# Three banks for the units, scores by single heads, and another order of steps

## What was changed

The units take three banks in place of two, named in the list of units, which also has a half (0 or 1) of the step for each. Scores and exponentials go by single heads, in three banks in place of two pairs of banks. The copies of the maxima move from ScalarE to VectorE. The steps of all engines stand in another order. Cut from the diff: semaphore counts that follow from it, and the set-up of the gate in the first iterations, which takes other banks.

```diff
@@ -50,18 +50,18 @@
 UNITS = [
-    (0, "vv1", 3), (0, "pv3", 4),
-    (1, "mt1", 3), (1, "tr0", 4),
-    (2, "tr1", 4), (2, "qk0", 0),
-    (3, "at", 4),
-    (4, "pv0", 3), (4, "op0", 4),
-    (5, "op1", 4), (5, "mt0", 2),
-    (6, "pv1", 3), (6, "ps", 5), (6, "qk1", 0),
-    (7, "vv0", 2), (7, "pv2", 3),
+    (0, 0, "vv0", 3, 0), (0, 1, "vv1", 3, 1),
+    (1, 0, "mt1", 3, 2), (1, 1, "pv3", 4, 0),
+    (2, 0, "qk0", 0, 1), (2, 1, "tr0", 4, 2),
+    (3, 0, "tr1", 4, 0), (3, 1, "pv0", 3, 2),
+    (4, 0, "mt0", 2, 0), (4, 1, "qk1", 0, 2),
+    (5, 0, "at", 4, 1), (5, 1, "pv1", 3, 0),
+    (6, 0, "op0", 4, 1), (6, 1, "op1", 4, 2),
+    (7, 0, "ps", 5, 0), (7, 1, "pv2", 3, 1),
 ]
-NAMES = [u[1] for u in UNITS]
-LAG = {u[1]: u[2] for u in UNITS}
-BANK = {name: n % 2 for n, name in enumerate(NAMES)}
+NAMES = [u[2] for u in UNITS]
+LAG = {u[2]: u[3] for u in UNITS}
+BANK = {u[2]: u[4] for u in UNITS}
 TAKEN_IN = {name: 2 if name[:2] in ("vv", "op") else 1 for name in NAMES}
 MAXLAG = 6
...
@@ -206,6 +206,7 @@
         banks = ([ps_score[:, a, n:n + 2, :].rearrange("p t d -> p (t d)") for a in range(2) for n in (0, 2)]
                  + [ps_max[:, a].rearrange("p t d -> p (t d)") for a in range(2)] + [ps_unit[:, a] for a in range(2)])
+        UNIT_BANKS = (6, 7, 3)
         sums = [banks[n // 2][:, n % 2 * D:(n % 2 + 1) * D] for n in range(SUMS)]
         def summed(t):
             return x1[:, t, 0:D] if t in BY_VECTOR else sums[t % SUMS]
...
@@ -257,7 +258,7 @@
         s_out = sem("out_written")
         def unit(name, dt=F32):
-            bank = ps_unit[:, BANK[name], :]
+            bank = banks[UNIT_BANKS[BANK[name]]]
             return bank if dt == F32 else bank.bitcast(dt)
         def wait_bank(pe, i, name):
...
@@ -275,6 +276,9 @@
                         else:
                             pe.wait_ge(emptied[other], TAKEN_IN[other] * (b + 1))
                     return
+
+        def score_bank(b, head):
+            return banks[(H * b + head) % 3]
         def is_filled(engine, b, name):
             engine.wait_ge(filled[name], b + 1)
...
@@ -474,26 +478,26 @@
             pool.wait_ge(s_setup_pool, 4)
             pool.wait_ge(s_rot, 16)
             for i in range(ITERATIONS):
-                if runs(i, 1):
-                    split(i - 1, 0)
+                if runs(i, 5):
+                    scale_and_shift(i - 5)
+                if runs(i, 1) and i - 1 not in BY_DVE:
+                    split(i - 1, 1)
                 if i == 2:
                     pool.wait_ge(s_const, 16)
                     pool.tensor_copy(x1[:, :, D], c("answer")).then_inc(s_setup_pool, 1)
                     pool.tensor_copy(running16[:, 0], c("first")).then_inc(s_running, 1)
                 if runs(i, 4):
                     residual(i - 4)
-                if runs(i, 1) and i - 1 not in BY_DVE:
-                    split(i - 1, 1)
                 if runs(i, 6):
                     place_rows(i - 6, 0)
-                if runs(i, 6):
-                    place_rows(i - 6, 1)
                 if runs(i, 0):
                     turn(i, 0)
                 if runs(i, 5):
                     running_sums(i - 5)
-                if runs(i, 4):
-                    scale_and_shift(i - 4)
+                if runs(i, 6):
+                    place_rows(i - 6, 1)
+                if runs(i, 0):
+                    split(i, 0)
                 if runs(i, 0) and i not in BY_DVE:
                     turn(i, 1)
...
@@ -521,14 +525,16 @@
                 is_filled(act, b, name)
                 nc.scalar.copy(dst, src).then_inc(emptied[name], 1)
-            def exp(b, pair):
-                slot = pair % 4
-                act.wait_ge(s_score, 8 * b + pair + 1)
-                if pair >= 4:
+            def exp(b, head):
+                pair = head // 2
+                act.wait_ge(s_score, H * b + head + 1)
+                if head % 2 == 0 and pair >= 4:
                     act.wait_ge(filled[f"pv{(pair - 4) // 2}"], b + 1)
-                elif b >= 1:
+                elif head % 2 == 0 and b >= 1:
                     act.wait_ge(filled[f"pv{(pair + 4) // 2}"], b)
-                nc.scalar.activation(probs[:, slot], ps_score[:, pair % 2], ACT.Exp, scale=SCALE).then_inc(s_exp, 1)
+                nc.scalar.activation(probs[:, pair % 4, 2 * (head % 2):2 * (head % 2) + 2],
+                                     score_bank(b, head).rearrange("p (k t) -> p k t", k=ST), ACT.Exp, scale=SCALE
+                                     ).then_inc(s_exp, 1)
             def exchange(b, j):
...
@@ -546,11 +552,6 @@
                     act.wait_ge(s_stack[(b - 2) % 3], 16 * STACK_DMAS * ((b - 2) // 3 + 1))
                 two = slice(2 * j, 2 * j + 2)
                 nc.scalar.copy(planes[:, b % 2, two, 0], rope_a[:, two]).then_inc(s_high[j], 1)
-
-            def maxima_twice(b, g):
-                act.wait_ge(s_red, 16 * b + 8 * g + 8)
-                nc.scalar.copy(max_twice[:, :, g].rearrange("p t (l h) -> p t l h", l=2),
-                               negmax[:, :, g].unsqueeze(2).to_broadcast([P, ST, 2, 8])).then_inc(s_twice, 1)
             def maxima_high(b, g):
                 is_filled(act, b, f"mt{g}")
...
@@ -601,57 +602,59 @@
             for i in range(ITERATIONS):
                 for step in range(8):
-                    if step == 4 and runs(i, 3):
-                        pv_out(i - 3, 0)
-                    elif step == 6:
-                        if runs(i, 2):
-                            maxima_rows(i - 2, 0)
-                        if runs(i, 3):
-                            pv_out(i - 3, 1)
+                    if step == 2 and runs(i, 4):
+                        pv_out(i - 4, 3)
+                    elif step == 5 and runs(i, 2):
+                        maxima_high(i - 2, 0)
                     if runs(i, 3):
-                        exp(i - 3, step)
+                        exp(i - 3, 2 * step)
                     if step == 0:
-                        if runs(i, 3):
-                            maxima_twice(i - 3, 1)
-                            v_out(i - 3, 1)
                         if runs(i, 4):
-                            pv_out(i - 4, 3)
-                        if runs(i, 5):
-                            exp_of_logits(i - 5)
-                    elif step == 1:
-                        if runs(i, 3):
-                            maxima_high(i - 3, 1)
+                            pv_out(i - 4, 2)
                         if runs(i, 1):
                             high_plane(i - 1, 1)
                             if i - 1 in BY_ACT:
                                 stack_plane(act, i - 1, 1, 0)
+                    elif step == 1:
+                        if runs(i, 3):
+                            v_out(i - 3, 1)
+                            maxima_high(i - 3, 1)
+                    elif step == 4:
+                        if runs(i, 3):
+                            pv_out(i - 3, 0)
+                    elif step == 5:
+                        if runs(i, 0):
+                            high_plane(i, 0)
+                    elif step == 6:
+                        if runs(i, 3):
+                            pv_out(i - 3, 1)
+                        if runs(i, 2):
+                            maxima_rows(i - 2, 0)
+                    if runs(i, 3):
+                        exp(i - 3, 2 * step + 1)
+                    if step == 0:
+                        if runs(i, 3):
+                            v_out(i - 3, 0)
+                    elif step == 1:
                         if runs(i, 5):
-                            normalise(i - 5)
+                            exp_of_logits(i - 5)
                     elif step == 2:
                         if runs(i, 3):
                             maxima_rows(i - 3, 1)
+                        if runs(i, 5):
+                            normalise(i - 5)
+                    elif step == 3:
                         if runs(i, 0):
                             exchange(i, 0)
-                    elif step == 3:
-                        if runs(i, 4):
-                            turned_out(i - 4, "at", attnT[:])
                     elif step == 4:
-                        if runs(i, 2):
-                            maxima_twice(i - 2, 0)
                         if runs(i, 5):
                             first_expert(i - 5)
                     elif step == 5:
-                        if runs(i, 2):
-                            maxima_high(i - 2, 0)
-                    elif step == 7:
+                        if runs(i, 4):
+                            turned_out(i - 4, "at", attnT[:])
+                    elif step == 6:
                         if runs(i, 0):
                             exchange(i, 1)
-                        if runs(i, 2):
-                            v_out(i - 2, 0)
-                        if runs(i, 0):
-                            high_plane(i, 0)
-                        if runs(i, 3):
```

(128 more changed lines are left out.)

## The program it belongs to

```python
q, k, v = x @ q_w.T + q_b, x @ k_w.T + k_b, x @ v_w.T + v_b      # x: 16 x 256 x 256, 16 heads of 16
q, k = apply_rope(q), apply_rope(k)
probs = softmax(einsum('bhqd,bhkd->bhqk', q, k) / sqrt(16))
a = einsum('bhqk,bhkd->bhqd', probs, v)                          # heads side by side
x = layernorm(x + a @ out_w.T + out_b)
p = sigmoid(x @ gate_w.T); the best 2 of 16 experts, weights normalised
x = layernorm(x + sum of w_e * (silu(x @ gate_e) * (x @ up_e)) @ down_e)
```

## Where the time went without the edit

| what | before |
|---|---|
| median of three runs | 627.48 us |
| the profiled execution's own time, its span | 629.67 us, 627.9 us |
| busy share PE, DVE, ACT, POOL | 85%, 61%, 53%, 60% |
| from 104 to 400 us: busy PE, DVE, ACT, POOL | 265.05, 210.66, 192.51, 211.85 us of 296.00 |
| granted TensorE clock, 30 to 104 us, 104 to 400 us | 0.94, 1.00 |
| from 460 to 600 us: busy PE | 134.69 us of 140.00 |
| exponentials of a pair of heads (ACT) | 1.02 us each, 128 of them |

### Its profile

How to read it: one execution, slowest core, us unless ns; L and a number is a source line. 1 busy time by engine, 2 the same in 40 slices (tenths; PEclk the granted TensorE clock), 3 DMA queues, 4 the chain that set the end, 5 groups by cost and what they waited for, 6 DMA issues and landing times.

```text
span 627.9 us, 13545 instructions
## 1 busy us (share of the span) xinstructions
PE 534.3 (85%) x3803; PEld 394.3 (63%) x3803; DVE 386.1 (61%) x1155; ACT 335.9 (53%) x769; POOL 379.8 (60%) x471
## 2 busy tenths in 40 slices
PE   7688889889889889889898898843699999999792
PEld 6555656656656566566566555522588888887582
DVE  3667468677677677676686687443255555555362
ACT  2106566657657657657657666740355555542053
POOL 7516637668768768768768771464155555656153
PEclk9679999999999999999999999996799999999797
DMA  9623344454454354354343354116355555553983
GB/s 297 190 74 91 92 125 115 120 171 129 135 141 129 101 143 118 106 148 118 88 135 102 83 151 158 52 44 179 107 162 162 166 161 164 164 162 107 337 333 134
DMA packets 97864, 89.42 MB, mean 142 GB/s; under 512 B 8608, under 2 KB 88224, under 8 KB 97408
## 3 DMA queue, kind: packets, MB, share of 16 engines
q1 hardware_dynamic: 88464, 67.62, 36.9%
q0 software_dynamic: 6864, 18.82, 10.1%
q10 hardware_dynamic: 2464, 2.11, 1.3%
HBM read 40.08 MB, written 27.10 MB: 107 GB/s over the span
## 4 chain that ended last, share of the span: by engine, by line
PE 62%; DVE 15%; issue 7%; SPq 4%; DMA 4%; ACT 3%; POOL 3%; ACTq 2%; POOLq 0%; DVEq 0%
PE ps_score L1171 11%; PE ps_unit L1034 8%; PE ps_unit L1055 7%; DVE negmax L731 6%; PE ps_max L1019 5%; PE ps_unit L1185 5%; PE ps_score L1007 5%; PE ps_unit L1072 4%; DVE rope_a L739 3%; PE ps_score L1163 3%; PE ps_unit L1039 3%; SPq L308 2%; PE ps_score L1198 2%; DVE mT L749 2%; PE ps_max L1179 1%
## 5 line engine op out<-in xcount | busy, mean ns | idle before, releaser
L731 DVE TENSOR_REDUCE negmax<-ps_max 128x2 f32<-128x512 f32 x256 | 172.3, 683 | 87.2 <-PE ps_max L1019 85.5
L531 ACT ACTIVATE probs<-ps_score 128x1024 f32<-128x1024 f32 x128 | 130.2, 1021 | 23.9 <-PE ps_score L1007 21.0
L505 POOL DMA_INDIRECT ys_dram<-planes,answer_i x79 | 75.7, 959 | 71.3 <-issue 47.1
L1019 PE MATMUL ps_max<-stacks 96*128 96x256 bf16 x512 | 99.0, 275 | 10.0 <-DVE negmax L731 8.9
L430 POOL TENSOR_TENSOR rope_b<-rope_b,cst 128x512 f32<-128x512 f32 x30 | 38.3, 1278 | 77.6 <-ACT rope_b L540 77.4
L1055 PE MATMUL ps_unit<-probs,V 128*32 128x256 f32 x1024 | 68.5, 385 | 18.1 <-ACT rope_b L540 16.9
L1171 PE MATMUL ps_score<-wgu,V 128*128 x316 | 82.2, 383 | 0.0
L1007 PE MATMUL ps_score<-stacks 98*128 98x256 bf16 x512 | 77.3, 273 | 1.5 <-DMA stacks<-mT 1.5
L422 POOL DMA_INDIRECT xs_dram<-x,slot_i x64 | 63.3, 989 | 18.4 <-issue 17.2
L1019 PEld LDWEIGHTS ps_max<-stacks 96*128 96x128 bf16 x512 | 44.3, 98 | 44.0 <-DVE negmax L731 19.7
L1034 PE MATMUL ps_unit<-xT_b,wqk 128*128 128x256 f32 x240 | 61.0, 399 | 4.8 <-ACT rope_b L540 1.8
(11 more groups left out here) (167 smaller groups left out, 973.9 us busy)
## 6 DMA issues: line engine op xcount, KB each, us to landing
stacks<-planes SPq DMA_DIRECT2D x372, 64.0 KB
probs<-xs_dram SPq DMA_DIRECT2D x79, 129.0 KB, 2.2
xT_b<-in_xT SPq DMA_DIRECT2D x16, 256.0 KB, 2.9
wgu<-in_gup SPq DMA_DIRECT2D x8, 512.0 KB, 5.3
xn<-in_x SPq DMA_DIRECT2D x16, 256.0 KB
stacks<-ys_dram SPq DMA_DIRECT2D x3, 1024.0 KB, 11.3
wgu<-ys_dram SPq DMA_DIRECT2D x3, 1024.0 KB, 13.1
out<-x SPq DMA_DIRECT2D x6, 512.0 KB, 3.2
```

The source lines that it names most:

```text
L505: pool.indirect_dma_start(out=ys_dram, out_offset=bass.IndirectOffsetOnAxis(ap=answer_i[:, u4:u4 + 1], axis=0), in_=yb[:, u4, :], in_offse ...
L531: nc.scalar.activation(probs[:, slot], ps_score[:, pair % 2], ACT.Exp, scale=SCALE).then_inc(s_exp, 1)
L731: V_.tensor_reduce(negmax[:, :, h // 8, h % 8], ps_max[:, h % 2], X, ALU.max, negate=True).then_inc(s_red, 1)
L1019: mm = T.matmul(ps_max[:, head % 2, qt, :], stacks[0:QROWS, b % 3, 0, head, qt * P:(qt + 1) * P], stacks[0:QROWS, b % 3, 1, head, :], star ...
```

## Expected

The batch loop, 23.80 us an iteration, bounds through what in-order TensorE finds unfinished: 7.5 us of waits, less 1.3 and about 1, adds some 5.3 us over about 14.5 iterations, 77 us, giving 704 us, range 665 to 735.

## On the chip

The edit cost 16.3% of the run time.

The change makes the kernel slower: 729.85 us, the median of four runs (729.34 to 733.04), against 628.09 us before in the same comparison. The ratio is 1.1633, with a 95% interval from 1.1584 to 1.1682. The forecast was 704 us, in a range from 665 to 735.

What follows compares the result with a forecast made beforehand.

Steps and rivals of the forecast that it cites:

- The four waits: TensorE's waits before pv0, mt0, pv1 and op1 for banks emptied late; together 7.5 us in each full iteration.
- pv0: TensorE step whose bank is emptied by a VectorE weighing behind reduction 7; loss about 2.9 us an iteration.
- mt0: TensorE step whose bank is emptied on VectorE by reduction 8, then a weighing; loss about 1.4 us an iteration.
- pv1: TensorE step needing the bank of mt0, emptied by VectorE's step on mT; loss about 2.0 us an iteration.
- op1: TensorE step needing the exchange, which stands behind exponential 13; loss about 1.2 us an iteration.
- pv2: PV of group 2 on TensorE; its 1.30 us wait for the second projection's exchange goes, with three banks.
- Single heads: Exponentials by single heads on ScalarE, claimed to cost it a little, within its idle time; no size given.
- the strongest way to a faster kernel: VectorE and ScalarE run far enough ahead; only the 1.30 us goes, in some 15 iterations: about 608 us.

## Review

### Why the prediction was right, and what it left out

The forecast was slower, 704 us in a range from 665 to 735; measured were 729.85 us, a ratio of 1.1633. The main cause of the loss is the order of steps on VectorE and ScalarE, set against TensorE's: it frees four PSUM banks only after the engine has handled the very head whose maximum or score TensorE computed just before it wants the bank. TensorE then stands idle 6.53 us in each iteration, and behind two of these waits its clock falls, which costs 2.7 us more. With those steps moved up (and a few others, to make room), the three banks, single heads and TensorE's order left as changed, the kernel took 620.39 us against 629.64 before, ratio 0.9831.

- The four waits were named one by one, and all four opened. TensorE waits before pv0 and mt0 for the two weighings of the attention (VectorE), before pv1 for the step on mT (VectorE), before op1 for the exchange of the second projection (ScalarE). Forecast were 2.9, 1.4, 2.0 and 1.2 us; the trace shows 2.42, 1.41, 1.51 and 1.19. The sum of 7.5 us was 6.53, and over the execution they come to 88.5 us. For pv0, VectorE needs about 4.1 us from the end of maximum 5 in place of the 4.6 that were added up. For pv1, VectorE needs 2.5 us from the end of maximum 10 in place of 2.7, and TensorE's work meanwhile fills 1.0 us in place of 0.7; of that the lower clock makes 0.15, for with the clock held up the wait is 1.66. With the step on mT and the exchange alone moved up, the wait of op1 vanished, that of pv1 fell to 0.3 us, and the kernel took 698.59 us.
- The wait of 1.30 us before pv2, for the same exchange, was to go, with about 1 us of smaller ones. It did: the regular waits before (1.30 us for the exchange, 0.58 for mT, 0.47 for a reduction in an iteration looked at closely) come to 2.35 us, and from 104 to 400 us after TensorE has only the four new ones.
- Single heads were taken to cost little. They do: handed over by single heads alone, in the old order, the kernel took 630.86 us against 629.64, ratio 1.002 (0.9991 to 1.0049).
- The step that the forecast left out is TensorE's clock. Every time was taken from rows at 2.4 GHz (granted clock 1.00 from 104 to 400 us before). After the waits of 2.42 and 1.41 us the granted clock is 0.51 for 6.1 us, so the second projection takes 3.62 us in place of 1.89. From the start of mt0 to the next score behind that stretch, the same work takes 6.14 us, and 3.27 us where the clock was held: 2.87 us in an iteration, of which the wait of pv1 takes 0.15 back. With three unread matmuls put into each of the two waits, and the same releases, an iteration took 28.04 us in place of 30.75 and the kernel 697.06 us, ratio 1.1059 in place of 1.1633.

The Trainium skill, on the page "TensorE: Matmul & The Clock Gate", section "A second HAM failure mode: psum-queue depth-cycling", tells of a kernel that cycled through PSUM banks and was briefly idle between groups of matmuls, so that its clock went back and forth; this trace agrees, with 0.51 for 6.1 us and 1.00 for most of the rest of an iteration.

The balance of one iteration in the steady part: 6.53 us of new waits, less 2.35 of old ones, plus 2.87 for the clock, is 7.05; the iteration grew by 30.75 - 23.80 = 6.95. Forecast were 5.3, because the waits were set 1 us too long and the clock at nothing. These two errors have opposite signs, and that they partly cancel is luck: with the waits at their true length and still no clock, the same sum over 14.5 iterations would have given about 690 us. The measured time lies 5 us inside the range. Over the execution, the four waits against the three old ones make 58.5 us (88.5 + 4.2 - 34.2), TensorE's matmuls are busy 40.3 us longer, and the one wait for the set-up of the gate is 11.9 us in place of 5.6: 105 us, where the loop grew by 102.5. With all four banks freed early the set-up's wait is 7.2 us, with only those of pv1 and op1 11.7; why it comes later wasn't tried by itself.

What the forecast named as the strongest way to a faster kernel, that VectorE and ScalarE run far enough ahead for no wait to open, at about 608 us, is what the order of the change rules out: neither can run ahead of a maximum or a score that TensorE hasn't computed. With the steps moved up it comes near, at 620.39 us.

### What to carry to other kernels

A further buffer shortens a wait only if the step that empties it stands early enough in its engine's order. For every bank, write down the last step that TensorE issues before it refills the bank; if the emptying step stands behind the consumer of that one, the wait comes back in each iteration, as it did here for four banks, whatever the busy shares say. Then ask what the idle time does to the clock, and price the work behind it at the lower level; where a wait can't be removed, a few matmuls that end inside it can be worth more than they cost.

### What the runs showed that was not expected

No single idle time of TensorE in the steady part was longer than 2.42 us, yet two of them, 2.42 and 1.41 us with 1.6 us of work between, were followed by 6.1 us at 1.2 GHz, in iteration after iteration. Three matmuls of 256 columns in each of the two waits, 1.4 to 1.6 us of work whose result nobody reads, kept the granted clock at 1.00 from 104 to 400 us and took about 33 us off the kernel (697.06 against 729.85); eight and five of them, 3.7 and 2.3 us, kept it too but took the gain away again (727.12).
